# Loads in pieces of 16 partitions and other stages, clears dropped, message ends split group by group, in a graph network kernel

### What is the reference?

```python
edge_index = stack([src, dst])
x = layernorm(x + L0(x))   # two graph convolutions, weighted by rsqrt(degree)
x = layernorm(x + L1(x))   # x[src] summed by dst
x = layernorm(x + L2(x))   # per edge: silu(bn(concat(x_i, x_j - x_i) @ W.T)), summed by row
x = layernorm(x + L3(x))   # relational attention over edge types, softmax by dst

# L0, one convolution:
norm = dinv[src] * dinv[dst]
out = segment_sum((h @ W)[src] * norm[:, None], dst) + b
# L2, the edge messages:
e = concat((x_i, x_j - x_i), axis=1)
h = einsum('ec,oc->eo', e, W) * inv + (beta - mean * inv)
x_out = segment_sum(h * sigmoid(h), row)
```

### Which lines change?

The id arrays, the node rows and the table of ends are moved in pieces: the largest multiple of 16 partitions, and the rest (`pieces`). The weights are loaded in the setup stage, the node rows in the degree stage. The doubled digits are written by ScalarE in setup. The keys stage has three slots of gathered ids; `counts` is cleared in columns 125 to 127 alone, `planes` and the end planes not at all, and the products that read them contract over 125 rows rather than 128. In the ends stage each group of blocks is split into planes right after it is computed, and the table is stored in two halves.

```diff
...
 PLANES = 3
+KEY_SLOTS = 3
 ROUNDER = 12582912.0
...
         self.dst_near = sb("dst_near", [P, cols], mybir.dt.bfloat16)
-        self.dst_high = sb("dst_high", [P, cols], mybir.dt.bfloat16)
-        self.dst_low = sb("dst_low", [P, cols], mybir.dt.bfloat16)
+        self.dst_digits = sb("dst_digits", [P, 2, cols, 2], mybir.dt.bfloat16)
         self.base = sb("base", [1, plan.groups], I32)
...
         self.psum = ctx.enter_context(nc.psum_tensor("psum", [P, 8 * 512], F32))
-        self.keys_got, self.sort_got = ([ctx.enter_context(nc.semaphore(f"{stage}_got{k}")) for k in range(2)]
-                                        for stage in ("keys", "sort"))
+        self.keys_got, self.sort_got = ([ctx.enter_context(nc.semaphore(f"{stage}_got{k}")) for k in range(n)]
+                                        for stage, n in (("keys", KEY_SLOTS), ("sort", 2)))
     def nodes(self, nc, ctx, plan):
...
         self.wide = sb("wide", [P, plan.npad])
-def setup_stage(nc, plan, chip, src, dst, etype, pair_keys):
+def pieces(rows):
+
+    whole = rows // 16 * 16
+    return [(at, to) for at, to in ((0, whole), (whole, rows)) if to > at]
+
+
+def weight_loads(w, a):
+
+    column, bn = "(p o) -> p o", w["bn"]
+    return [(w["w1"][:, :], a["w1"]), (w["b1"][:, :], a["b1"].rearrange(column, o=1)),
+            (w["w2"][:, :], a["w2"]), (w["b2"][:, :], a["b2"].rearrange(column, o=1)),
+            (w["edge"][:, :], a["edge_w"]), (bn[:, 0:1], a["gamma"].rearrange(column, o=1)),
+            (bn[:, 1:2], a["beta"].rearrange(column, o=1)), (bn[:, 2:3], a["mean"].rearrange(column, o=1)),
+            (bn[:, 3:4], a["var"].rearrange(column, o=1)),
+            (w["res"][:, 0, :], a["res_w1"]), (w["res"][:, 1, :], a["res_w2"])]
+
+
+def setup_stage(nc, plan, chip, src, dst, etype, pair_keys, weights):
...
                         rows = min(end, full) - first
-                        sp.dma_start(raw[a][i][0:rows, :], array[first * GROUP:(first + rows) * GROUP]
-                                     .rearrange("(g e) -> g e", e=GROUP)).then_inc(raw_loaded[a], 16)
+                        for at, to in pieces(rows):
+                            sp.dma_start(raw[a][i][at:to, :], array[(first + at) * GROUP:(first + to) * GROUP]
+                                         .rearrange("(g e) -> g e", e=GROUP)).then_inc(raw_loaded[a], 16)
                         if end > full:
...
                                          array[full * GROUP:plan.e].rearrange("(g e) -> g e", g=1)).then_inc(raw_loaded[a], 16)
+                for out, source in weights:
+                    sp.dma_start(out, source).then_inc(weights_loaded, 16)
                 for i, (first, end) in enumerate(halves):
...
                 sp.wait_ge(keys_stored, 16 * len(halves))
+                sp.wait_ge(weights_loaded, 16 * len(weights))
             @block.gpsimd
...
                 n = len(halves)
+                loads = 1 + sum(len(pieces(min(end, full) - first)) for first, end in halves)
                 jobs = [(a, i) for a in range(3) for i in range(n)]
...
                     if i == 0:
-                        dve.wait_ge(raw_loaded[a], 16 * (n + 1))
+                        dve.wait_ge(raw_loaded[a], 16 * loads)
                     if k >= 2:
...
                 nc.vector.tensor_single_scalar(dst_i[:, :], dst_i[:, :], WIN.bit_length() - 1, op=ALU.arith_shift_right)
-                dve.drain()
-                nc.vector.tensor_copy(chip.dst_low[:, :], type_i[:, :])
-                nc.vector.tensor_copy(chip.dst_high[:, :], dst_i[:, :])
+                dve.drain().then_inc(digits_ready, 1)
                 nc.vector.tensor_scalar(valid[:, :], dst_f[:, :], 0.0, None, ALU.is_ge)
...
                 nc.vector.tensor_scalar(chip.dst_slow[:, :], dst_f[:, :], off[:, 1:2], None, ALU.add)
+
+            @block.scalar
+            def _(act):
+                act.wait_ge(digits_ready, 1)
+                for k, digit in enumerate((dst_i, type_i)):
+                    nc.scalar.copy(chip.dst_digits[:, k, :, :], broadcast(digit[:, :], 2, 2))
             @block.tensor
...
         digits = sb("digits", [P, max(highs, WIN)], bf16)
-        twice = sb("twice", [P, 2, plan.groups * SUB, 2], bf16)
+        twice = chip.dst_digits
         high, low = sb("high", [P, 2, step, highs], bf16), sb("low", [P, 2, step, WIN], bf16)
...
                 dve.wait_ge(digits_ready, 1)
-                for k, digit in enumerate((chip.dst_high, chip.dst_low)):
-                    nc.vector.tensor_copy(twice[:, k, :, :], broadcast(digit[:, :], 2, 2))
-                dve.drain()
+
                 def pair(b, used, cols):
...
             def _(sp):
+                by_block_x = x.rearrange("(b p) d -> p b d", p=BLK)
+                for at, to in pieces(BLK):
+                    sp.dma_start(x_blocks[at:to, :, :], by_block_x[at:to]).then_inc(x_loaded, 16)
                 sp.wait_ge(cum_ready, 1)
...
                 sp.wait_ge(blocks_loaded, 16)
+                sp.wait_ge(x_loaded, 16 * len(pieces(BLK)))
 def table_rows(table):
...
         at = 2 * plan.nb * D
-        self.raw_dst, self.raw_src = (self.room32(BLK, at + k * 4 * CAP, [2, CAP], I32) for k in range(2))
+        self.raw_dst, self.raw_src = (self.room32(BLK, at + 2 * k * KEY_SLOTS * CAP, [KEY_SLOTS, CAP], I32) for k in range(2))
+        at += 4 * (KEY_SLOTS - 2) * CAP
         self.src_f, self.dst_f, self.high, self.inside = (
...
         self.pair = self.room32(BLK, at + 16 * CAP, [4, CAP]).rearrange("p (s k) e -> p s k e", s=2)
-        self.at_i, self.at_col = sb("at_i", [BLK, plan.per], I32), sb("at_col", [BLK, 2], I32)
+        self.at_i, self.at_col = sb("at_i", [BLK, plan.per], I32), sb("at_col", [BLK, KEY_SLOTS], I32)
         self.few_raw, self.few = sb("few_raw", [BLK, 2, 2], I32), sb("few", [BLK, 4, 2])
...
                     pool.wait_ge(at_ready, c + 1)
-                    if c >= 2:
-                        pool.wait_ge(pair_ready, c - 1)
-                    lin.gather(pool, c % 2, src, dst, got[c % 2])
+                    if c >= KEY_SLOTS:
+                        pool.wait_ge(pair_ready, c - KEY_SLOTS + 1)
+                    lin.gather(pool, c % KEY_SLOTS, src, dst, got[c % KEY_SLOTS])
             @block.sync
             def _(sp):
-                sp.dma_start(lin.x[:, :, :], x.rearrange("(b p) d -> p b d", p=BLK)).then_inc(x_loaded, 16)
-                sp.dma_start(lin.b2_row[:, :], broadcast(b2, 0, BLK)).then_inc(x_loaded, 16)
-                sp.wait_ge(x_loaded, 32)
+                sp.dma_start(lin.b2_row[:, :], broadcast(b2, 0, BLK)).then_inc(b2_loaded, 16)
+                sp.wait_ge(b2_loaded, 16)
             @block.vector
...
                 dve.drain()
-                for c in range(2):
+                for c in range(min(KEY_SLOTS, C)):
                     nc.vector.tensor_copy(lin.at_col[:, c:c + 1], lin.at_i[:, c:c + 1]).then_inc(at_ready, 1)
-                nc.vector.memset(lin.counts[:, :, :, :], 0.0)
-                nc.vector.memset(lin.planes[:, :, :], 0.0)
+                nc.vector.memset(lin.counts[:, :, :, BLK:P], 0.0)
                 dve.wait_ge(bases, 4)
                 nc.vector.tensor_copy(lin.hot_iota[:, :], wide_iota[:, :])
-                dve.wait_ge(x_loaded, 32)
                 nc.vector.tensor_tensor(lin.y[:, :, :], lin.x[:, :, :], broadcast(lin.dinv[:, :], 2, D), ALU.mult)
...
                 for c in range(C):
-                    dve.wait_ge(got[c % 2], 32 * (c // 2 + 1))
+                    raw = c % KEY_SLOTS
+                    dve.wait_ge(got[raw], 32 * (c // KEY_SLOTS + 1))
                     if c >= 2:
                         dve.wait_ge(turned, c - 1)
-                    lin.keys_of(dve, c % 2, slice(c, c + 1))
-                    if c + 2 < C:
-                        nc.vector.tensor_copy(lin.at_col[:, c % 2:c % 2 + 1], lin.at_i[:, c + 2:c + 3]).then_inc(at_ready, 1)
+                    lin.keys_of(dve, raw, c % 2, slice(c, c + 1))
+                    if c + KEY_SLOTS < C:
+                        nc.vector.tensor_copy(lin.at_col[:, raw:raw + 1], lin.at_i[:, c + KEY_SLOTS:c + KEY_SLOTS + 1])\
+                            .then_inc(at_ready, 1)
                     dve.drain().then_inc(pair_ready, 1)
...
         for h in range(plan.nb):
-            last = self.nc.tensor.matmul(lin.sum_ps[s], lin.counts[:, s, h, :], lin.planes[:, h, :],
+            last = self.nc.tensor.matmul(lin.sum_ps[s], lin.counts[0:BLK, s, h, :], lin.planes[0:BLK, h, :],
                                          start=(h == 0), stop=(h == plan.nb - 1))
...
                     sp.wait_ge(conv.stored[s], 16 * (plan.nb // 2) + 16)
-def weights_stage(nc, plan, w, a):
+def weights_stage(nc, plan, w):
     with ExitStack() as ctx:
-        def sb(name, shape):
-            return ctx.enter_context(nc.sbuf_tensor(name, shape, F32))
-
         chip = w["chip"]
-        w2d, bn = sb("w_edge", [D, 2 * D]), sb("w_bn", [D, 8])
-        res = sb("w_res", [D, 2, D])
```

(88 more changed lines are left out.)

### What does the profiler show before the change?

One profiled execution on the slowest core, in us unless ns is written; L12 is line 12 of the kernel. 1 busy time (PEld: TensorE's weight loads), 2 busy tenths in 40 slices (PEclk: granted clock), 3 DMA queues, 4 the chain that ended last, 5 costly groups with the idle time before them and its releaser, 6 DMA issues. The chain is left out here.

```text
span 5496.4 us, 151636 instructions
## 1 busy us (share of the span) xinstructions
PE 3845.8 (70%) x53685; PEld 3299.8 (60%) x53685; DVE 4203.1 (76%) x6934; ACT 2038.2 (37%) x3336; POOL 1596.4 (29%) x1667
## 2 busy tenths in 40 slices
PE   2736888879957875888885894666666666666664
PEld 1625777658846774888885233555555555555554
DVE  5768999836678886999997435777777777777775
ACT  0004666522210012666664343333333333333331
POOL 0001000000000000000000005777777777777770
PEclk9999999969979996999998895555555555555556
DMA  0012333216625642777774895555555555555551
GB/s 22 0 32 97 131 131 131 120 70 219 224 108 182 220 181 93 217 213 214 213 214 115 321 399 164 140 145 142 142 144 140 145 141 143 144 141 144 142 144 19
DMA packets 739853, 830.95 MB, mean 151 GB/s; under 512 B 602019, under 2 KB 609936, under 8 KB 714205
## 3 DMA queue, kind: packets, MB, share of 16 engines
q1 hardware_dynamic: 685793, 719.39, 41.7%
q0 software_dynamic: 53984, 110.54, 8.1%
HBM read 636.82 MB, written 192.88 MB: 151 GB/s over the span
## 5 line engine op out<-in xcount | busy, mean ns | idle before, releaser
L2600 POOL DMA_INDIRECT a_srow<-relations,a_idx x1616 | 1548.7, 958 | 493.6 <-issue 492.0
L2745 PE MATMUL psum<-a_planes,a_hot 128*128 128x64 bf16 x12120 | 756.3, 241 | 56.4 <-DVEq L2626 50.7
L2745 PEld LDWEIGHTS psum<-a_planes,a_hot 128*128 128x128 bf16 x12120 | 686.4, 129 | 108.0 <-issue 79.8
L882 PE MATMUL psum<-lin_planes,lin_counts 128*128 128x192 bf16 x7650 | 668.3, 248 | 11.1 <-ACT lin_counts L819 5.6
L882 PEld LDWEIGHTS psum<-lin_planes,lin_counts 128*128 128x128 bf16 x7650 | 638.2, 99 | 23.6 <-issue 14.0
L2777 PE MATMUL psum<-a_weight,a_srow 128*65 128x40 f32 x3232 | 394.0, 308 | 297.3 <-ACT a_weight L2721 297.3
L720 DVE TENSOR_TENSOR lin_room<-lin_hot_iota,lin_cur 125x1024 bf16<-125x1024 bf16 (+1 forms) x742 | 581.7, 853 | 22.7 <-issue 15.4
L2777 PEld LDWEIGHTS psum<-a_weight,a_srow 128*65 128x65 f32 x3232 | 370.5, 229 | 323.5 <-issue 323.5
L2712 ACT CAST a_planes<-psum 128x768 bf16<-128x768 f32 x202 | 161.4, 799 | 1016.6 <-DVEq L2621 1016.6
L1977 PE MATMUL psum<-e_now,e_lines 128*128 128x64 bf16 x8100 | 476.8, 193 | 60.5 <-DVE e_lines L1859 58.6
L819 ACT CAST lin_counts<-psum 128x500 bf16<-128x500 f32 (+1 forms) x689 | 410.3, 710 | 285.0 <-PE psum L864 281.4
(11 more groups left out here) (421 smaller groups left out, 7028.2 us busy)
## 6 DMA issues: line engine op xcount, KB each, us to landing
e_lines<-edge_keys SPq DMA_DIRECT2D x200, 832.0 KB, 5.1
lin_counts<-count_store SPq DMA_DIRECT2D x100, 1600.0 KB, 6.2
relations<-r_rows SPq DMA_DIRECT2D x49, 2048.0 KB, 6.3
count_store<-lin_counts SPq DMA_DIRECT2D x50, 1600.0 KB, 5.2
a_win<-relations SPq DMA_DIRECT2D x808, 96.0 KB
a_keys<-pair_keys SPq DMA_DIRECT2D x202, 256.0 KB, 4.1
a_ef<-in_edge_attr_dram SPq DMA_DIRECT2D x201, 256.0 KB
a_srow<-relations,a_idx POOLq DMA_INDIRECT x1616
```

The costliest lines, as they stand in the source:

```text
L882: last = self.nc.tensor.matmul(lin.sum_ps[s], lin.counts[:, s, h, :], lin.planes[:, h, :], start=(h == 0), stop=(h == plan.nb - 1))
L2600: pool.indirect_dma_start(out=srow[:, b, j, 0:2 * D], out_offset=None, in_=table, in_offset=bass.IndirectOffsetOnAxis(ap=idx[:, b, j:j + 1 ...
L2745: last = nc.tensor.matmul(head_ps[b][:, j * D:(j + 1) * D], hot[:, b, c, j * P:(j + 1) * P], planes[:, b, k, q, c, :], start=(c == 0 and k ...
```

### How long did it take before?

| | before |
|---|---|
| median of 3 runs | 5503.4 us (5499.63 to 5506.32) |
| the profiled execution | 5498.19 us, span 5496.4 us |
| busy share of TensorE, VectorE, ScalarE, GpSimd | 70%, 76%, 37%, 29% |
| setup, small weights | 0 to 95 us, 95 to 106 us |
| degrees, sort, keys | 106 to 323 us, 323 to 363 us, 363 to 450 us |
| counts and linear layers, from 450 us | to 2,088 us |
| ends of the edge messages | 2,088 to 2,161 us |
| first issues of the id loads (lines 155, 158) | dst at 4.17, src at 5.54, types at 13.41 us |
| table load of ScalarE at the start of the weights stage | 1.28 us, at 95.01 us |
| clears of `counts` (line 625) and `planes` (line 626) | 5.39 and 4.06 us |
| clear of the end planes (line 1708) | 8.06 us, 2,091.05 to 2,099.11 us |
| doubled digits (line 356) | 1.84 and 1.93 us |
| 16 weight loads of 128 rows x 98 columns (line 396) | 1.41 us |
| mean weight load: line 864 (125 rows), line 882 (128 rows) | 101 ns, 99 ns |
| three weight loads of the edge products (line 1977) | 0.16 us from start to start |

### What was predicted before the run?

Stages run one after another on one core, so time taken from the front chain comes off the end. Terms of minus 29, 2, 7, 4, 20, 12 and 16 sum to minus 90: 5,413 us, range 5,394 to 5,440.

### Faster or slower?

Faster: a run takes 1.6% less time than it did.

The changed kernel takes 5412.81 us (median of 6 executions, 5409.85 to 5443.34) beside 5503.9 us of the kernel before: a ratio of 0.9843 with a 95% interval of 0.9821 to 0.9865, or 91 us less. Single executions of both kernels come out some 30 us high now and then (5443.34 us here, 5526 and 5527 us of the kernel before beside a median of 5497.35 us); the profiled ones do not.

The account below looks back on a forecast made before the run.

Parts of the forecast that it names:

- Id loads and the rest of setup: Setup: 73-row loads cut into 64 and 9 rows, minus 29 us; two conversions moved to ScalarE, minus 2.
- Small weights: Weights stage: the 8.5 us wait goes, but a 1.3 us table load hidden under it comes out, minus 7 us.
- Doubled digits: Degree stage: 3.8 us of copies leave it, minus 4 us.
- Keys, to the start of `y`: Keys stage: the 9.7 us wait ahead of `y` and nearly all clears (5.4 and 4.1 us) go, minus 20.
- Ten rounds of gathers: Keys stage loop: a third gather slot hides the 12.1 us of waits, minus 12 us.
- Ends of the edge messages: Ends stage: products start 7 us earlier, about 3 us a group, 13 odd rows store some 13 us; minus 16.
- The strongest way to slower: Edge stage: 125-row weight loads lose the quick form, adding 546 us, so 5,960 us; slower given 0.05.

### Why was the prediction right, and where a step missed?

The time was forecast at 5,413 us and measured at 5412.81 us. Nearly all of the gain is time that VectorE spent on waits for transfers and on clears, or all engines on a store, in stages that follow one another: 29 us of the id loads in setup, 21 us ahead of `y` in the keys stage, 19 us in the ends stage, 10 us in the rounds of gathers and 7 us ahead of the small weights. The stages add up because every stage waits for the one before. That the total agrees to 0.2 us is luck: single stages missed by 3 us one way and by 2 us the other, and stretches forecast as unchanged moved by 0.8, 1 and 2 us.

**Id loads and the rest of setup: forecast -29 and -2, measured -29.2 and -1.8.** This is the largest part, and its cause is the number of rows in a transfer. Before, 73 rows of 4 KB ran at a share of 0.06 of the 16 transfer engines and 25 GB/s; after, with the 73 rows in pieces of 64 and 9, all id loads together run at 0.91 and 245 GB/s. With cuts at 61 and 12 rows, so as many transfers, the setup stage was 24.3 us longer again; with 60 and 13 rows it was as short as with 64 and 9. The forecast put the slow load down to an odd row count; what the runs show is divisors: up to 16, 61 and 73 have none but one, while 60 has 15 and the odd 13 has itself. The Trainium skill, page "DMA: Bandwidth & Descriptors", section "Why a DMA increments its semaphore by 16 and not by 1", states that rule: the engines used are the largest number up to 16 that divides the slowest dimension of both sides. By that rule 73 and 61 rows go to 1 engine, 125 and 115 to 5, 64 and 112 to 16, 60 to 15, 65 and 13 to 13. The traces agree: the share was 0.06 with 73 rows and 0.10 with 61 (small weight loads ran beside them), where one engine of 16 is 0.06, and 0.36 with 125 rows and 0.34 with 115, a little above the 0.31 of five.

**Small weights: forecast -7, measured -7.1.** The wait of 8.5 us for the loads is gone, and the table load of 1.28 us came out from under it: VectorE now waits 1.3 us for ScalarE there. This and the next term are read from the two traces; no run undid them.

**Doubled digits: forecast -4, measured -3.6.** These copies of the id digits, each written twice, left the degree stage: ScalarE writes them in setup in two casts of 2.88 us while VectorE goes on.

**Keys, to the start of `y`: forecast -20, measured -21.0.** Ahead of `y`, the node rows times `dinv`, a load and two clears ran side by side, and the later of the two set the time. Before, `y` started 22.1 us into the stage, on the load, 9.7 us after the clears were done. With the whole load put back into this stage, and two gather slots, `y` started at 22.5 us although the clears were gone but for one of 0.31 us. With the clears put back and the rows early, it started at 12.3 us, and in the changed kernel at 1.1 us. So moving the load is worth 9.8 us by itself, dropping the clears is worth nothing by itself, and both together 21. Two things stay open. The wait before ended on the row of `b2`, whose issue behind the node rows took 19.18 us; in the changed kernel that issue takes 0.26 us and `y` no longer waits for it, and no run takes the two apart. And the load was not tried in pieces in its old place: in the degree stage its 112 and 13 rows took some 8 us (192 GB/s from 69 to 77 us), so cutting it there might have given part of this as well.

**Ten rounds of gathers: forecast -12, measured -10.0**, and 0.8 us more is lost ahead of them, where `y` is split into planes. The forecast took all 12.1 us of waits for gathered ids off; 1.6 us stay as gaps between rounds. With two slots again, and the node rows late, the rounds took 50.3 us instead of 39.2 and waited 12.3 us for gathers.

**Ends of the edge messages: forecast -16, measured -19.0. This is the step that missed.** The table is stored in two halves, each as 112 and 13 rows, and the forecast had the 13 odd rows of the second half still store slowly, some 13 us. They do not: the last group was computed at 2,062 us and the next stage started at 2,071 us, 9 us later. From 2,063 to 2,070 us the transfer engines were 0.90 busy and moved 236 GB/s, nearly all of the 1.66 MB of that half, both pieces. Thirteen rows are a good count, for the reason above. Two smaller terms went the other way: without the clear the groups start 6.2 us earlier rather than 7, and VectorE needs 3.26 us a group instead of 3, so the last group was computed 44.5 us into the stage instead of 42. Of the 19 us, dropping the clear is worth 6.1 (measured by putting it back), and cutting at 112 rather than at 115 rows 7.5. The other 5 us would be storing the first half early and splitting the planes inside the groups; those two were not undone one by one, so that share is not shown.

**The strongest way to slower did not happen.** It was that weight loads of 125 rows would lose the quick form, with a product every 53 ns, and the edge stage would grow by 546 us. In the changed kernel the weight loads of 125 rows by 128 columns average 98 ns in the edge stage, as with 128 rows before, and three products still follow each other every 0.16 us. All stages behind the ends together changed by 2 us, less than the 4 to 8 us by which these two profiles differ there from those of the four other runs.

### What carries over to other kernels?

Look at the busy share of the transfer engines while an engine waits for a load: here 0.06 and 0.34 to 0.36 meant that the row count, not the bytes, set the time. Cut such a transfer at a row count with a divisor close to 16 and not above it (60, 64, 65 and 112 have one and were quick; 61 and 115 have none and were slow), and look at the rest in the same way. Where a load and a clear run side by side ahead of the same instruction, price them as the later of the two: here dropping 9.5 us of clears was worth nothing until the load that ended at 22 us had been moved.

### What did the runs show of the hardware?

Indirect gathers of GpSimd take longer to issue while VectorE is at the plane split. In the kernel before, the first four took 1.2 us each, three of them wholly under the first clear; in the changed kernel, under the split and, in the last line, behind it:

```profile
322.00 1.33 POOL L590 DMA_INDIRECT lin_room<-in_dst_dram,lin_at_col  x1 [0.20 <-issue]
323.64 4.24 POOL L590 DMA_INDIRECT lin_room<-in_src_dram,lin_at_col  x1 [0.31 <-issue]
328.18 4.00 POOL L590 DMA_INDIRECT lin_room<-in_dst_dram,lin_at_col  x1 [0.30 <-issue]
332.49 2.40 POOL L590 DMA_INDIRECT lin_room<-in_src_dram,lin_at_col  x1 [0.30 <-issue]
335.19 4.43 POOL L590 DMA_INDIRECT lin_room<-in_dst_dram,lin_at_col  x1 [0.30 <-issue]
339.93 1.21 POOL L590 DMA_INDIRECT lin_room<-in_src_dram,lin_at_col  x1 [0.30 <-issue]
```

VectorE was slower too: the split took 17.2 us there, and 16.4 us in the kernel before, where the first gathers had been issued ahead of it. With the clears put back, the first five gathers took 1.2 us each, three of them wholly under the first clear, and the sixth, issued during the second, took 4.97 us; so which instructions of VectorE hold the gathers, and whether a clear can, is not settled by these traces. The Trainium skill, page "SBUF — State Buffer", section "SBUF: two separate sides", states that GpSimd cannot write the descriptors of its transfers while VectorE runs an operation in a two-port mode, which locks GpSimd out of the port pair they share. The issues of 2.40 to 4.43 us under the split fit that, though no run tells the instructions of the split apart. It cost little here, as no round waited for a gather afterwards.
